# A 3x3 attention block over rows: the softmax exponential, its band loads, the store of x1 and the row preparation are put in another order

## The chip, the cores and the metric

One program on one core of a Trainium2 chip. The metric is the device time of one execution in microseconds (us); smaller is better. Engines go by their short names: PE (TensorE), DVE (VectorE), ACT (ScalarE), POOL (GpSimd), SP (SyncE, which here only issues transfers).

## The reference, cut to what matters

The input x is (4, 128, 128, 128): image, row, column, channel. Two layers follow one another.

```python
# layer 0
g   = groupnorm(x)                                  # 32 groups, per image
att = softmax(scale * (g @ w_qkv.T) in groups of 9) # 4 heads x 9 x 9 per pixel
v   = einsum('pij,bnpj->bnpi', w_v, 3x3 patches of g)
out = att @ v                                       # per head, 9 positions
y   = the 9 positions of out, added back where their patches lie (fold)
x1  = x + y @ w_proj.T
# layer 1
out = x1 + conv3x3(sign(batchnorm(groupnorm(x1))), sign(W) * mean|W|)
```

Layer 0's matrices are split in the kernel into a high and a low half-precision part; products use high x high, high x low and low x high.

## The kernel before

It runs in stages: weights are prepared, the statistics of x are summed (until about 170 us), then comes the main stage (about 170 to 2710 us), which computes x1 and its sums, and then the second layer (to 3075 us). The change touches the main stage alone.

The main stage goes through the 512 rows of the batch in 256 pairs. A step `s` is one pair; four steps (`u` = 0 to 3) make one turn of a loop. Each engine has its own `step(i, u)` and the engines meet at semaphores, so the order within an engine is written out by hand. Inside one step an engine works on pairs of different age: `valid(i, u, d)` and `place(i, u, d)` stand for pair `s + d`.

PE (L721) in a step: logits of the pair's first row, values group 0, projection of pair s-6 (`project`, L709), logits of the second row, values group 1, first half of the bands of pair s-4 (`bands`, L683), values group 2, transposes of x of pair s+2 (L645), second half of the bands. Values group 2 reads the pair ahead and so waits for `ends_done` of pair s+1; the projection waits for `fold_done`; the bands wait for `vt` (values) and `band` (attention weights), which come through DMA.

ACT (L773): high parts of values 0 and 1 (`values_hi`, L770), on odd u six of the thirteen loads of `band` (`load_bands`, L754; SP issues the other seven), the exponential (L784, needs `d_done` of both rows), high part 2, a copy of x (L792), the normalised rows `xf` (L797), the high part `a_s` of the attention weights (L802, needs `an`), `carry` (L806, needs `fold_done`).

DVE (L850): the row maxima and their subtraction for both rows (L820, L822), low parts of values 0 and 1 (`values_lo`, L847), x1 of pair s-6 (L869), the sum of the exponentials (L828, needs `e_done`), its reciprocal (L831; on u = 0 and 3 two short operations more, L837 and L840), low part 2, the fold of pair s-4 (L879, needs `y_done`).

POOL (L892): waits for `xf` of pair s+1, low part of the attention weights of pair s-1 (L902), high and low part of the prepared rows `xn` of pair s+1 (L905, L907), square of x1 of pair s-7 (L917), the ends of the prepared rows (L919, L920, which raise `ends_done`), the sum of x1 (L922), the normalised weights `an` of pair s (L927, needs the reciprocal), the sum of squares (L931).

SP (L623): waits for the bands of the step before, loads x of pair s+4, on even u writes the values to `vt` and the attention weights to a scratch in HBM (L603 to L612), on odd u issues seven loads of `band` (L620), and then waits for x1 of pair s-6 and stores it (L634 to L637).

Of the kernel before, what the change touches and what calls it, by code (L numbers as in the profile page):

```python
# [31 lines left out]
W = 128  # L32
# [6 lines left out]
JT = 13  # L39
# [140 lines left out]
def build_kernel(nc, x, w_qkv, w_v, w_proj, gamma, beta, w_bin, out):  # L180
# [24 lines left out]
    with ExitStack() as ctx:  # L205
# [22 lines left out]
        with ExitStack() as l0:  # L228
# [276 lines left out]
            with ExitStack() as c:  # L505
# [82 lines left out]
                with nc.Block() as block:  # L588
                    @block.sync
                    def _(sp):  # L590
# [32 lines left out]
                        def step(i, u):  # L623
                            s = 4 * i + u


                            after(sp, y_done, least(i, s - 4))
                            if valid(i, u, 4):
                                load_x(i, u, 4)
                            if u % 2 == 0 and valid(i, u, -1):  # L630
                                load_values(i, u)
                            if u % 2 == 1 and valid(i, u, -2):
                                load_bands(i, u)
                            if valid(i, u, -6):  # L634
                                slot, it = place(i, u, -6)
                                sp.wait_ge(x1_done, s - 5)
                                sp.dma_start(x1_d[bass.ds(2 * s - 12, 2)].rearrange("r w c -> w r c"), x1_s[:, slot]).then_inc(s_st[slot], 16)  # L637

                        run_steps(sp, step)
                        for k in range(4):  # L640
                            sp.wait_ge(s_st[k], 16 * IT)
# [111 lines left out]
                    def _(act):  # L753
                        def load_bands(i, u):  # L754
# [4 lines left out]
                            for j in range(1, JT, 2):  # L759
# [13 lines left out]
                        def step(i, u):  # L773
# [4 lines left out]
                            if u % 2 == 1 and valid(i, u, -2):  # L778
                                after(act, y_done, least(i, s - 4))
                                load_bands(i, u)  # L780
                            if valid(i, u, 0):
                                act.wait_ge(d_done, 2 * s + 2)
                                ep = e[:, u % 2].rearrange("p r x q -> p (r x q)")
                                act.activation(ep, ep, ACT.Exp, scale=exp_scale[:, 0:1]).then_inc(e_done, 1)  # L784
                            if valid(i, u, 2):
# [3 lines left out]
                            if valid(i, u, 0):  # L789
                                values_hi(i, u, 2)  # L790
                            if valid(i, u, 2):
# [16 lines left out]

                        run_steps(act, step)

                    @block.vector
                    def _(dve):
# [37 lines left out]
                        def step(i, u):  # L850
# [7 lines left out]
                            if valid(i, u, 0):  # L858
# [3 lines left out]
                                values_lo(i, u, 1)  # L862
                            if valid(i, u, -6):
# [6 lines left out]
                                                  x_keep[:, bass.ds(it % XR, 1), slot].rearrange("p a r c -> p (a r c)"), ALU.add).then_inc(x1_done, 1)  # L870
                            if valid(i, u, 0):
# [19 lines left out]
                    def _(pool):  # L891
                        def step(i, u):  # L892
                            s = 4 * i + u
                            if valid(i, u, 1):
                                slot, it = place(i, u, 1)
                                rows = xn[:, :, 2 * slot:2 * slot + 2]
                                xv = xf[:]
                                pool.wait_ge(xf_done, s + 2)
                                after(pool, v_done, 3 * s - 5)
                            if valid(i, u, -1):  # L900
                                pool.wait_ge(ahi_done, s)
                                pool.tensor_tensor(a_rows((u - 1) % 4, 1), an[:].rearrange("p r q (j c) -> p r (q j) c", c=DH),  # L902
                                                   a_rows((u - 1) % 4, 0), ALU.subtract).then_inc(alo_done, 1)
                            if valid(i, u, 1):
                                pool.tensor_copy(rows[:, 0, :, TILES:TILES + W], xv).then_inc(xhi_done, 1)  # L905
                                pool.wait_ge(xhi_done, s + 2)
                                pool.tensor_tensor(rows[:, 1, :, TILES:TILES + W], xv, rows[:, 0, :, TILES:TILES + W],  # L907
                                                   ALU.subtract).then_inc(xlo_done, 1)
                                pool.wait_ge(xlo_done, s + 2)
                            if valid(i, u, -7):  # L910
                                slot, it = place(i, u, -7)
                                img = it // IPI
                                pool.wait_ge(x1_done, s - 6)
                                after(pool, stat_done, s - 7)
                                x1p = x1_s[:, slot].rearrange("p r c -> p (r c)")
                                sum_p, sq_p = (t[:, bass.ds(img, 1), :].rearrange("p a c -> p (a c)") for t in (acc_sum, acc_sq))
                                pool.tensor_tensor(x1_sq[:], x1p, x1p, ALU.mult).then_inc(sq_done, 1)  # L917
                            if valid(i, u, 1):
                                pool.tensor_copy(rows[:, :, :, 0:TILES - 1], rows[:, :, :, W + 1:W + TILES]).then_inc(ends_done, 1)  # L919
                                pool.tensor_copy(rows[:, :, :, W + TILES + 1:XW], rows[:, :, :, TILES:2 * TILES - 1]).then_inc(ends_done, 1)  # L920
                            if valid(i, u, -7):
                                pool.tensor_tensor(sum_p, sum_p, x1p, ALU.add).then_inc(sq_done, 1)  # L922
# [7 lines left out]
                            if valid(i, u, -7):  # L930
                                pool.tensor_tensor(sq_p, sq_p, x1_sq[:], ALU.add).then_inc(stat_done, 1)  # L931

# [205 lines left out]
```

## Time and profile before

| | us |
|---|---|
| median of 3 runs | 3064.74 |
| lowest, highest | 3061.16, 3080.54 |
| the profiled execution | 3076.44 |
| its span, first to last instruction | 3074.7 |

| engine | busy share of the span |
|---|---|
| PE | 89% |
| DVE | 73% |
| POOL | 56% |
| ACT | 48% |

The share of busy time is a mean over all stages. Times in the rows further down count from the start of the span. A matmul starts before the one ahead of it has ended, so PE's starts are a better measure than its ends. Issuing a DMA is not counted as busy time of the engine that issues it, though the engine's next instruction stands behind it.

### The profile page before, as it was taken

The numbers are of one execution on the slowest core, as the hardware profiler recorded it, in microseconds if no ns is written. First come the engines' busy times: TensorE is split into PE (matmuls) and PEld (weight loads), VectorE is DVE, ScalarE is ACT, GpSimd is POOL, SyncE is SP. The second block draws the span as 40 slices with busy tenths as digits, with TensorE's granted clock in tenths as the row PEclk, the third lists the DMA queues.
The fourth block names the chain that finished last, engine by engine and source line by source line (L and its number), as shares of the span: only waits on it lengthen the run. The fifth ranks groups of instructions, "written<-read, shape, count | busy, mean of one in ns | idle before, by whom it ended". The sixth has DMA issues, their size and how long they took to land. (4 is left out here: it accounts for less than half of the span.)

```text
span 3074.7 us, 158542 instructions
## 1 busy us (share of the span) xinstructions
PE 2740.3 (89%) x64857; PEld 2476.0 (81%) x64857; DVE 2252.7 (73%) x3787; ACT 1480.3 (48%) x2220; POOL 1714.1 (56%) x2324
## 2 busy tenths in 40 slices
PE   7869999898999999899999899998889999959999
PEld 3368888887888888888888788888888888849998
DVE  9967777776777777677777677777677777738888
ACT  3445555554555555455555455555455555513332
POOL 2046666666666666666666666666666666620000
PEclk9989999999999999999999999999999999969999
DMA  6647777777677777677777777777777777737777
GB/s 233 222 135 213 217 219 219 218 217 218 198 220 223 219 217 223 200 220 218 218 216 216 199 224 217 217 220 214 209 215 223 220 217 217 215 109 209 220 220 200
DMA packets 629671, 650.83 MB, mean 212 GB/s; under 512 B 46560, under 2 KB 461220, under 8 KB 625064
## 3 DMA queue, kind: packets, MB, share of 16 engines
q1 hardware_dynamic: 553128, 602.74, 66.5%
q10 hardware_dynamic: 76032, 39.84, 5.3%
q8 instruction: 497, 8.14, 1.1%
q14 instruction: 14, 0.11, 0.0%
HBM read 188.34 MB, written 152.06 MB: 111 GB/s over the span
## 5 line engine op out<-in xcount | busy, mean ns | idle before, releaser
L668 PE MATMUL ps_v<-wv_h,xn 128*128 128x128 f16 x9216 | 913.6, 221 | 100.5 <-POOL xn L920 76.9
L702 PE MATMUL ps_y<-band,vt 117*64 117x45 f16 (+1 forms) x40960 | 873.2, 204 | 49.2 <-issue 47.0
L702 PEld LDWEIGHTS ps_y<-band,vt 117*64 117x64 f16 x40960 | 808.8, 117 | 116.3 <-issue 58.5
L770 ACT ACTIVATE v_s<-ps_v 128x768 f16<-128x768 f32 x768 | 619.5, 807 | 561.2 <-PE ps_v L668 559.8
L927 POOL TENSOR_TENSOR an<-e,ri 128x648 f32<-128x648 f32 x256 | 481.6, 1881 | 703.1 <-issue 549.3
L668 PEld LDWEIGHTS ps_v<-wv_h,xn 128*128 128x128 f16 x9216 | 740.8, 99 | 144.2 <-POOL xn L920 81.3
L668 PE MATMUL ps_v<-wv_l,xn 128*128 128x128 f16 x4608 | 821.6, 220 | 7.7 <-issue 7.7
L847 DVE TENSOR_TENSOR v_s<-ps_v,v_s 128x768 f16<-128x768 f32 x768 | 718.0, 948 | 91.0 <-ACT v_s L770 90.6
L820 DVE TENSOR_REDUCE mx<-ps_l 128x36 f32<-128x324 f32 x512 | 251.3, 491 | 319.4 <-PE ps_l L678 319.4
L668 PEld LDWEIGHTS ps_v<-wv_l,xn 128*128 128x128 f16 x4608 | 454.4, 99 | 29.4 <-issue 8.0
L902 POOL TENSOR_TENSOR a_s<-an,a_s 128x648 f16<-128x648 f32 x256 | 376.0, 1469 | 72.9 <-ACT a_s L802 71.0
L802 ACT ACTIVATE a_s<-an 128x648 f16<-128x648 f32 x256 | 190.3, 744 | 376.2 <-POOL an L927 376.2
L828 DVE TENSOR_REDUCE sm<-e 128x72 f32<-128x648 f32 x256 | 210.6, 823 | 201.5 <-ACT e L784 201.5
L717 PE MATMUL ps_m<-wp,y_s 128*128 128x128 f32 x2048 | 294.2, 287 | 62.7 <-DVE y_s L879 57.2
L784 ACT ACTIVATE e<-e,exp_scale 128x648 f32<-128x648 f32 x256 | 212.9, 832 | 257.1 <-issue 257.1
L678 PE MATMUL ps_l<-wq_h,xn 128*128 128x324 f16 x1024 | 302.5, 308 | 34.3 <-issue 14.2
L717 PEld LDWEIGHTS ps_m<-wp,y_s 128*128 128x128 f32 x2048 | 254.1, 195 | 77.7 <-issue 67.1
L1045 PE MATMUL ps_c<-wbin,xb 128*128 128x128 f16 x4512 | 273.2, 219 | 0.0
L822 DVE TENSOR_TENSOR e<-ps_l,mx 128x324 f32<-128x324 f32 x512 | 253.6, 495 | 17.6
L1045 PEld LDWEIGHTS ps_c<-wbin,xb 128*128 128x128 f16 x4512 | 258.0, 98 | 0.0
L879 DVE TENSOR_TENSOR y_s<-ps_y,carry 128x512 f32<-128x512 f32 x256 | 175.6, 686 | 92.0 <-PE ps_y L702 91.4
L1063 ACT ACTIVATE xb<-ps_t,sign 128x512 f16<-128x512 f32 x128 | 99.8, 781 | 215.3 <-PE ps_t L1029 215.2
(199 smaller groups left out, 3094.3 us busy)
## 6 DMA issues: line engine op xcount, KB each, us to landing
vt<-v_s SPq DMA_DIRECT2D x1024, 234.0 KB
a_scratch<-a_s SPq DMA_DIRECT2D x128, 648.0 KB, 5.8
vt<-v_s SPq DMA_DIRECT2D x256, 216.0 KB
band<-a_scratch SPq DMA_DIRECT2D x896, 50.6 KB
band<-a_scratch ACTq DMA_DIRECT2D x768, 50.6 KB
xc<-in_x SPq DMA_DIRECT2D x32, 1024.0 KB, 4.8
x_in<-in_x SPq DMA_DIRECT2D x256, 128.0 KB, 4.2
x_scratch<-x_s SPq DMA_DIRECT2D x256, 128.0 KB, 4.4
```

Source lines behind the costliest of these rows:

```text
L668: last = pe.matmul(ps_v[k][:, o:o + C], xn[:, a, row, TILES * dj:TILES * dj + W], wv[b][:, q * C:(q + 1) * C], start=n == 0, stop=n == 2)
L678: last = pe.matmul(ps_l[:, 0:LOG], xn[:, a, row, TILES:TILES + W], wq[b][:], start=n == 0, stop=n == 2)
L702: last = pe.matmul(o[:, col:col + hi - lo, r:r + 3], vt[0:KT, slot // 2, t, row, 64 * h:64 * h + 64], win[:, h, l, lo:hi, :], start=tile = ...
L717: last = pe.matmul(ps_m[:, r * C:(r + 1) * C], y_s[:, slot, a, off:off + W], wp[:, a, :], start=a == 0, stop=a == 1)
L770: act.activation(vp[:, :, :, 0, :], ps_v[(u + g) % 2][:, 0:768].rearrange("p (q h d) -> p q h d", q=3, d=HD), ACT.Copy).then_inc(vhi_done, 1)
L784: act.activation(ep, ep, ACT.Exp, scale=exp_scale[:, 0:1]).then_inc(e_done, 1)
L820: dve.tensor_reduce(mx[:, r, :], lv, AX.X, ALU.max).then_inc(mx_done, 1)
L822: dve.tensor_tensor(e[:, u % 2, r], lv, mx[:, r, :].unsqueeze(2).to_broadcast([P, NPH, K2]), ALU.subtract).then_inc(d_done, 1)
L847: dve.tensor_tensor(vp[:, :, :, 1, :], ps_v[(u + g) % 2][:, 0:768].rearrange("p (q h d) -> p q h d", q=3, d=HD), vp[:, :, :, 0, :], ALU.su ...
L902: pool.tensor_tensor(a_rows((u - 1) % 4, 1), an[:].rearrange("p r q (j c) -> p r (q j) c", c=DH), a_rows((u - 1) % 4, 0), ALU.subtract).th ...
L927: pool.tensor_tensor(an[:], e[:, u % 2].rearrange("p r x q -> p r q x"), ri[:, u % 2].unsqueeze(2).to_broadcast([P, 2, K2, NPH]), ALU.mult ...
L1045: last = pe.matmul(o, src[:, dj:dj + W], wbin[:, 3 * di + dj, :], start=di == 0 and dj == 0, stop=di == 2 and dj == 2)
```

## The change

Four edits, all in the main stage:

- SP no longer stores x1. ACT waits for x1 of pair s-6 and issues the store as the last thing of its step, behind `carry`; the final wait for these stores moves to ACT too.
- ACT's exponential stands directly behind high part 1. On odd u four of ACT's six `band` loads follow it, and the last two stand behind high part 2.
- DVE computes x1 between low part 0 and low part 1, not behind both.
- POOL's step begins with `an` and the sum of squares; the preparation of rows, the low part of the attention weights, the square and the sum of x1 follow, for pairs one further on than before (the blocks ahead of `an` in the listing above, with `valid(i, u, 1)`, `-1` and `-7`, are gone from there; the diff shows the new ones).

```diff
@@ SP step
-                            if valid(i, u, -6):
-                                slot, it = place(i, u, -6)
-                                sp.wait_ge(x1_done, s - 5)
-                                sp.dma_start(x1_d[bass.ds(2 * s - 12, 2)].rearrange("r w c -> w r c"), x1_s[:, slot]).then_inc(s_st[slot], 16)
 
                         run_steps(sp, step)
-                        for k in range(4):
-                            sp.wait_ge(s_st[k], 16 * IT)
@@ ACT load_bands and step
-                        def load_bands(i, u):
+                        def load_bands(i, u, cut):
...
-                            for j in range(1, JT, 2):
+                            for j in range(1, JT, 2)[cut]:
...
                                 values_hi(i, u, 0)
                                 values_hi(i, u, 1)
-                            if u % 2 == 1 and valid(i, u, -2):
-                                after(act, y_done, least(i, s - 4))
-                                load_bands(i, u)
-                            if valid(i, u, 0):
                                 act.wait_ge(d_done, 2 * s + 2)
                                 ep = e[:, u % 2].rearrange("p r x q -> p (r x q)")
                                 act.activation(ep, ep, ACT.Exp, scale=exp_scale[:, 0:1]).then_inc(e_done, 1)
+                            if u % 2 == 1 and valid(i, u, -2):
+                                after(act, y_done, least(i, s - 4))
+                                load_bands(i, u, slice(0, 4))
...
                             if valid(i, u, 0):
                                 values_hi(i, u, 2)
+                            if u % 2 == 1 and valid(i, u, -2):
+                                load_bands(i, u, slice(4, 6))
...
+                            if valid(i, u, -6):
+                                slot, it = place(i, u, -6)
+                                act.wait_ge(x1_done, s - 5)
+                                act.dma_start(x1_d[bass.ds(2 * s - 12, 2)].rearrange("r w c -> w r c"), x1_s[:, slot]).then_inc(s_st[slot], 16)
+
                         run_steps(act, step)
+                        for k in range(4):
+                            act.wait_ge(s_st[k], 16 * IT)
@@ DVE step
                                 values_lo(i, u, 0)
-                                values_lo(i, u, 1)
                             if valid(i, u, -6):
...
                                                   x_keep[:, bass.ds(it % XR, 1), slot].rearrange("p a r c -> p (a r c)"), ALU.add).then_inc(x1_done, 1)
+                            if valid(i, u, 0):
+                                values_lo(i, u, 1)
                             if valid(i, u, 0):
                                 softmax_sum(i, u)
@@ POOL step
                             if valid(i, u, -7):
+                                sq_p = acc_sq[:, bass.ds(img, 1), :].rearrange("p a c -> p (a c)")
                                 pool.wait_ge(sq_done, 2 * (s - 6))
                             if valid(i, u, 0):
                                 pool.wait_ge(r_done, s + 1)
...
                                                    ALU.mult).then_inc(an_done, 1)
                             if valid(i, u, -7):
                                 pool.tensor_tensor(sq_p, sq_p, x1_sq[:], ALU.add).then_inc(stat_done, 1)
+                            if valid(i, u, 2):
+                                pool.wait_ge(xf_done, s + 3)
+                                after(pool, v_done, 3 * s - 2)
+                            if valid(i, u, 0):
+                                pool.wait_ge(ahi_done, s + 1)
+                                pool.tensor_tensor(a_rows(u, 1), an[:].rearrange("p r q (j c) -> p r (q j) c", c=DH),
+                                                   a_rows(u, 0), ALU.subtract).then_inc(alo_done, 1)
+                            if valid(i, u, 2):
+                                pool.tensor_copy(rows[:, 0, :, TILES:TILES + W], xv).then_inc(xhi_done, 1)
...
+                            if valid(i, u, -6):
+                                pool.wait_ge(x1_done, s - 5)
+                                after(pool, stat_done, s - 6)
+                                pool.tensor_tensor(x1_sq[:], x1p, x1p, ALU.mult).then_inc(sq_done, 1)
+                            if valid(i, u, 2):
+                                pool.tensor_copy(rows[:, :, :, 0:TILES - 1], rows[:, :, :, W + 1:W + TILES]).then_inc(ends_done, 1)
+                                pool.tensor_copy(rows[:, :, :, W + TILES + 1:XW], rows[:, :, :, TILES:2 * TILES - 1]).then_inc(ends_done, 1)
+                            if valid(i, u, -6):
+                                pool.tensor_tensor(sum_p, sum_p, x1p, ALU.add).then_inc(sq_done, 1)
```

## Rows read from the trace of the kernel before

**Rows 1.** The page: the span of the profiled execution
```profile
span 3074.7 us, 158542 instructions
```
**Rows 2.** The line of the exponential: count, ns min/median/max, first and last start
```profile
L784 ACT ACTIVATE e<-e,exp_scale x256: 826/832/839, 174.9 to 2695.0; 128x648 f32<-128x648 f32 x128
```
**Rows 3.** Windows, one odd step (u=3) and the next: busy us by engine, PEclk, DMA share
```profile
984.56:993.25 8.69, 8.69 (x237) 8.14 (x233) 5.98 (x10) 5.12 (x8) 4.68 (x8) 1.00 0.78 213
993.25:1003.62 10.37, 8.97 (x238) 8.18 (x233) 8.56 (x17) 5.14 (x9) 8.22 (x10) 1.00 0.82 231
```
**Rows 4.** The waits, whole kernel: total us, times, longest
```profile
ACT e L784 <- issue: 257.1, 127, 3.6
DVE sm L828 <- ACT e L784: 201.5, 128, 3.5
...
PE ps_v L668 <- POOL xn L920: 76.9, 106, 2.6
...
PE ps_m L717 <- DVE y_s L879: 57.2, 68, 2.8
```
**Rows 5.** Groups by line, the bands on PE: busy, mean ns, idle before
```profile
L702 PE MATMUL ps_y<-band,vt 117*64 117x45 f16 (+1 forms) x40960 | 873.2, 204 | 49.2 <-issue 47.0 <-DMA band<-a_scratch 0.9 <-ACT carry L806 0.7
```
**Rows 6.** Timeline of PE in the two steps: start us, us, what, idle before
```profile
988.45 1.68 PE L702 MATMUL ps_y<-band,vt 117*64 117x39 f16 x80
...
995.44 1.15 PE L717 MATMUL ps_m<-wp,y_s 128*128 128x128 f32 x8 [0.60 <-DVE y_s L879]
...
1000.42 0.23 PE L668 MATMUL ps_v<-wv_h,xn 128*128 128x128 f16 x1 [0.81 <-POOL xn L920]
```
**Rows 7.** Timeline of ACT, the same two steps (ACTq: it issues DMAs)
```profile
988.56 0.81 ACT L770 ACTIVATE v_s<-ps_v 128x768 f16<-128x768 f32 x1 [1.55 <-PE ps_v L668]
988.62 2.32 ACTq L760 DMA_DIRECT2D band<-a_scratch  x6
991.06 0.84 ACT L784 ACTIVATE e<-e,exp_scale 128x648 f32<-128x648 f32 x1 [1.69 <-issue]
991.80 0.79 ACT L770 ACTIVATE v_s<-ps_v 128x768 f16<-128x768 f32 x1
...
996.44 0.58 ACT L806 ACTIVATE carry<-ps_y 128x512 f32<-128x512 f32 x1
996.92 0.80 ACT L770 ACTIVATE v_s<-ps_v 128x768 f16<-128x768 f32 x1
```
**Rows 8.** Timeline of DVE, the same two steps
```profile
988.49 1.87 DVE L847 TENSOR_TENSOR v_s<-ps_v,v_s 128x768 f16<-128x768 f32 x2
990.28 0.41 DVE L869 TENSOR_TENSOR x_s<-ps_m,x_keep 128x256 f32<-128x256 f32 x1
991.93 0.83 DVE L828 TENSOR_REDUCE sm<-e 128x72 f32<-128x648 f32 x1 [1.24 <-ACT e L784]
...
994.54 0.68 DVE L879 TENSOR_TENSOR y_s<-ps_y,carry 128x512 f32<-128x512 f32 x1
```
**Rows 9.** Timeline of POOL, the same two steps
```profile
993.90 1.86 POOL L927 TENSOR_TENSOR an<-e,ri 128x648 f32<-128x648 f32 x1 [4.12 <-issue]
...
1000.14 0.22 POOL L920 COPY xn<-xn 128x36 f16<-128x36 f16 x1
```
**Rows 10.** DMA queues from 994 to 996 us: ACT's queue
```profile
q10 hardware_dynamic: 41, 0.02, 4.9%
```
**Rows 11.** DMA issues by line, ns min/median/max: x1 store, ACT's band loads, SP's values
```profile
L637 SPq DMA_DIRECT2D x_scratch<-x_s x256: 373/411/1714, 234.9 to 2733.8; - x128
...
L760 ACTq DMA_DIRECT2D band<-a_scratch x768: 271/357/2032, 196.4 to 2711.9; - x192
...
L610 SPq DMA_DIRECT2D vt<-v_s x1280: 797/863/2182, 186.6 to 2709.3; - x183
```
**Rows 12.** Timeline of SP and ACT in the next odd step
```profile
1007.52 1.11 SPq L597 DMA_DIRECT2D x_in<-in_x  x1
...
1007.67 2.26 ACTq L760 DMA_DIRECT2D band<-a_scratch  x6
```

More of the change, by code:

```diff
@@ L893, in step @@
                             s = 4 * i + u
[L894 to L909, printed above, removed]
                             if valid(i, u, -7):
@@ L912, in step @@
                                 img = it // IPI
[L913 to L922, printed above, removed]
+                                sq_p = acc_sq[:, bass.ds(img, 1), :].rearrange("p a c -> p (a c)")
                                 pool.wait_ge(sq_done, 2 * (s - 6))
@@ L931, in step @@
                                 pool.tensor_tensor(sq_p, sq_p, x1_sq[:], ALU.add).then_inc(stat_done, 1)
+                            if valid(i, u, 2):
+                                slot, it = place(i, u, 2)
+                                rows = xn[:, :, 2 * slot:2 * slot + 2]
+                                xv = xf[:]
+                                pool.wait_ge(xf_done, s + 3)
[6 more added lines that the diff above has]
+                                pool.tensor_copy(rows[:, 0, :, TILES:TILES + W], xv).then_inc(xhi_done, 1)
+                                pool.wait_ge(xhi_done, s + 3)
+                                pool.tensor_tensor(rows[:, 1, :, TILES:TILES + W], xv, rows[:, 0, :, TILES:TILES + W],
+                                                   ALU.subtract).then_inc(xlo_done, 1)
+                                pool.wait_ge(xlo_done, s + 3)
+                            if valid(i, u, -6):
+                                slot, it = place(i, u, -6)
+                                img = it // IPI
+                                pool.wait_ge(x1_done, s - 5)
+                                after(pool, stat_done, s - 6)
+                                x1p = x1_s[:, slot].rearrange("p r c -> p (r c)")
+                                sum_p = acc_sum[:, bass.ds(img, 1), :].rearrange("p a c -> p (a c)")
+                                pool.tensor_tensor(x1_sq[:], x1p, x1p, ALU.mult).then_inc(sq_done, 1)
[4 more added lines that the diff above has]
+                                pool.tensor_tensor(sum_p, sum_p, x1p, ALU.add).then_inc(sq_done, 1)
                         run_steps(pool, step)
```

## The prediction, made before the changed kernel was run

> **What bounds the kernel now.** I first read the page for the span [rows 1]. The main stage is most of it: the exponential runs once a step, and its first and last start are 2520.1 us apart for 255 steps [rows 2], so a step takes 9.88 us on average.
>
> Then I laid windows over two neighbouring steps [rows 3]. The reader is to see that PE was busy for all of the first, which took 8.69 us, and that the second took 10.37 us at the same clock and with the same number of matmuls. So PE's own work is 8.69 us a step, and 256 x (9.88 - 8.69) = 305 us of the main stage are something else. PE is the engine to look at, and the question is who makes it wait.
>
> The view of waits answers [rows 4]. Two entries of PE stand out: 76.9 us for the ends of the prepared rows (POOL L920) ahead of the values, and 57.2 us for the fold (DVE L879) ahead of the projection. Together they are 134.1 us. The line groups add what this change can't touch, 47.0 us in which PE stood inside the bands with no releaser, and show that the bands waited only 0.9 us for their loads [rows 5].
>
> Last the timelines of one pair of steps, engine by engine. PE's two waits are both in the even step, 0.60 and 0.81 us [rows 6]. Followed back: on ACT six band loads are issued behind high part 1, for 2.32 us, and the exponential stands behind them: it starts at 991.06 though its input and its engine were free at 988.56 + 0.81 = 989.37 [rows 7]. DVE finished x1 at 990.69 and stood until 991.93 for the exponential [rows 8]. POOL's `an` stood 4.12 us and began at 993.90; behind it come `a_s`, the low part, the rows and their ends, finished at 1000.36, which released the values [rows 6, 9]. DVE's fold began late too, at 994.54 [rows 8], and released the projection. So both stalls have one origin, the exponential of the odd step, and the totals agree: 127 waits of the exponential, 128 of the sum behind it [rows 4], one per odd step.
>
> **The change part by part.**
>
> *Exponential ahead of the band loads.* In the pair shown it can start at 989.40, 1.66 us earlier, and end at 990.24. The sum on DVE then no longer waits for it but for DVE itself, which ends low part 1 and x1 at 990.69: it starts at 990.72 in place of 991.93, so 1.21 us of 1.24 are won [rows 8]. Over all odd steps that wait is 201.5 / 128 = 1.57 us [rows 4].
>
> What follows, with 1.21 us: the fold. The bands end at 993.25 [rows 3], and low part 2 needs high part 2, which starts at about 991.3 instead of 991.80; both leave DVE free for the fold at about 993.5 instead of 994.54, done at about 994.2. PE came to the projection 0.76 us before 995.44 (0.60 idle and about 0.16 of the usual overlap of matmuls), at 994.68 [rows 6]. That stall goes. Next the row ends: 1000.36 - 1.21 = 999.15. PE without the first stall is ready for values 2 at 993.25 + (988.45 - 984.56) + 1.6 of bands (1.68 less the overlap) = 998.74 [rows 3, 6]. So 0.4 us is left of 0.81. This pair is the worst kind, since u = 3 has DVE's two edge operations; an odd step u = 1 lacks them (about 0.4 us) and leaves nothing. The step after u = 0 has the edge operations as well, but the chain of u = 0 itself starts 0.76 us earlier on PE, which is about what PE gains, so I count nothing there.
>
> Sum of this edit: -134.1, and back come 64 x 0.4 = 26 us and, for odd steps whose issues run long, some 0.1 us in the other 192 steps = 19 us (an estimate from the spread of the issues, median 0.357, longest 2.03 us [rows 11]). Net -89 us. The two ends: nothing comes back and PE also sheds the 0.16 us of lost overlap at its waits, -134 - 20 = -155; or the POOL chain is 0.3 us longer per step than I drew it and 77 us more come back, -12.
>
> *Band loads cut in four and two.* The four cost 4 x 0.39 = 1.5 us from 989.46, so until 991.0; high part 2 could not start before PE's values 2 end, near 991.2. The last two are issued while high part 2 runs (0.79 us). Cover lost, each would cost 0.39 us a time. Behind them stand the copy of x, `xf` and `a_s`, and `a_s` waits for `an` anyway. The data: now the last packets of ACT's queue run just past 994 [rows 10], about 3.3 us behind the last issue at 990.94. Then the last issue is at 992.1 and the data is there at 995.4; PE wants it 3.89 us into the even step, at 997.1 [rows 3, 6]. There are 1.7 us to spare: 0 us.
>
> *x1 store on ACT.* 256 issues. ACT's sequencer issues while the engine works: in the pair the band loads began 0.06 us after high part 1 started [rows 7]. The store so lies under `carry` (0.58 us) and costs SP's median 0.411 us [rows 7, 11]; its wait for x1 is met since DVE finishes x1 at 990.69 [rows 8] and `carry` starts at 996.44. Behind it stands high part 0, which started 0.48 us after `carry` [rows 7]. 0 us; if the issue took the longest seen on SP, 1.71 us, high part 0 would be 1.2 us late, but `carry` itself comes up to 1.2 us earlier now, so even that is mostly covered. Both ends: 0 and, uncovered, 0.41 x 256 = 105 us. I take 0, as the row with the overlap is nearest.
>
> ACT's issues are not held up by SP's: at 1007.52 SP stood 1.11 us in one issue, while ACT began at 1007.67 and got six out in 2.26 us, 0.38 each, as in the pair before [rows 12, 7]. The Trainium skill, page "Perfetto Trace Analysis", section "DMA Instruction — HWDGE (DVE, Sync)", has the descriptor generator locked for exclusive use by an issue. By that rule the store would stand behind a value transfer of SP, 0.863 us at the median [rows 11], and high part 0 would be about 0.4 us late; by the row it is not, and by either the sum stays, as `carry` has moved up by more.
>
> *SP without the store.* SP issues 0.41 us less a step and no longer waits for x1, so its seven band loads and the values start earlier. PE waited 0.9 us for loads in all [rows 5], so this is worth 0 to 1 us. The Trainium skill, "DMA: Bandwidth & Descriptors", section "Issuing engines are not separate DMA queues", says that issuing from another engine saves only the sequencer's issue time; by it too this edit moves no data faster.
>
> *x1 between the low parts.* The same 0.41 us in another place. It can only help where low part 1 waits for ACT; x1 is read by POOL a step later. 0 us.
>
> *POOL's step turned.* Written out over the steps, the order is the same: `an`, squares, then rows of the pair two ahead, low part, square, ends, sum, `an`. With s replaced by s - 1 the waits are the same numbers. Only the loop's jump moves, from ahead of the low part to ahead of `an`, where POOL stands idle anyway (4.12 us [rows 9]). 0 us.
>
> The sum against the profiled execution: 3076.4 - 89 = 2987. It lay 11.7 us above the median of the runs, so the median becomes 2976 us.
>
> **The rivals.**
>
> *Better than drawn (2890).* All steps become like the clean one, with PE's stray gaps left: 9.88 - 9.2 = 0.68 us x 256 = 174 us. For it: the wait on the exponential is 1.57 us on average, more than in my pair. Against: DVE's own queue then ends last.
>
> *The stall stays on POOL (3053).* Behind `an` lie 6.5 us of a fixed chain on ACT and POOL (993.90 to 1000.36 [rows 9]) and ahead of it DVE's work; if the lap through them is 0.3 us a step longer than PE's, PE waits for the row ends in every step. For it: my margins are 0 to 0.4 us. Against: the 8.69 us step ran with no wait.
>
> *Slower (3104).* The store blocks ACT. Place: between `carry` and high part 0; it decides once the issue takes longer than `carry` (0.58) and the 1.2 us won, 1.8 us; at 2.3 us on average it costs 0.5 x 256 = 128 us and turns -89 into +39. For it: ACT's issues have reached 2.03 us [rows 11]. Against: the median is 0.36.
>
> *The exponential doesn't move.* It also waits for `d_done`; that came before 988.49, when low part 0 started [rows 8]. Practically excluded.
>
> **How the numbers follow.** Chances: the forecast 0.56, better 0.14, stall stays on POOL 0.20, slower 0.06, anything else 0.04. The forecast's own range is 2940 to 3020. For 8 in 10 I go part of the way into both neighbours: 2910 to 3045. About 1% (31 us) is what a measurement of this kernel can tell from no change. Faster by over 1% (below 3034): forecast, better and a little of the third, 0.80; within 1%: 0.14; slower: 0.06.
>
> **What would show it.** Right: the exponential's wait with no releaser gone from 257 us to a few; DVE's sum waiting less than 40 us for it; PE's waits for L920 and the fold from 134 to about 45 us, the rest of them in u = 0; a mean step near 9.5 us. Wrong: high part 0 starting behind a long store issue; PE waiting for `band`; the wait on the row ends in every step; or the gaps inside the bands growing by what the waits lost.

## The result and the profile after

| | before | after |
|---|---|---|
| median of 20 runs, us | 3067.2 | 3053.85 |
| lowest, highest | 3056.87, 3084.62 | 3028.45, 3077.97 |
| span of the profiled execution | 3074.7 | 3052.9 |

The ratio, which is that of the means without one slow run of the kernel after, is 0.9943, with a 95% interval of 0.992 to 0.9967: faster by 0.6%, some 17 us, where 89 us were forecast. A second session gave 0.993 (0.9904 to 0.9955).

The line of the exponential in the kernel after, as [rows 2]:

```profile
L774 ACT ACTIVATE e<-e,exp_scale x256: 825/827/835, 176.0 to 2671.5; 128x648 f32<-128x648 f32 x128
```

A step now takes (2671.5 - 176.0) / 255 = 9.79 us, against 9.88 before. The waits of the whole kernel, which answer to [rows 4]:

```profile
PE ps_y L696 <- issue: 112.4, 112, 2.9
PE ps_y L696 <- DMA band<-a_scratch: 36.6, 30, 3.4
PE ps_v L662 <- issue: 30.9, 35, 2.0
PE ps_l L672 <- issue: 27.1, 11, 6.2
...
PE ps_v L662 <- POOL xn L936: 7.2, 17, 2.2
```

Two more of the kernel before belong to them:

```profile
PE ps_v L668 <- issue: 28.4, 30, 2.3
PE ps_l L678 <- issue: 14.2, 9, 4.7
```

And some groups of the page (busy, mean ns, idle before and what ended it), the first one as [rows 5]:

```profile
L696 PE MATMUL ps_y<-band,vt 117*64 117x45 f16 (+1 forms) x40960 | 877.6, 205 | 149.4 <-issue 112.4
...
L711 PE MATMUL ps_m<-wp,y_s 128*128 128x128 f32 x2048 | 292.6, 287 | 6.5 <-DVE y_s L882 4.1
...
L774 ACT ACTIVATE e<-e,exp_scale 128x648 f32<-128x648 f32 x256 | 211.9, 828 | 0.0
L830 DVE TENSOR_REDUCE sm<-e 128x72 f32<-128x648 f32 x256 | 209.5, 818 | 1.2 <-ACT e L774 1.2
```

The reader is to see two things. All that the exponential's edit was to remove is gone: ACT's 257 us ahead of the exponential are 0, DVE's 201.5 us for it are 1.2, PE's 76.9 us for the row ends are 7.2 and its 57.2 us for the fold are 4.1. And nearly all of it has come back on the same engine. PE's idle time ahead of the bands' matmuls has gone from 49.2 to 149.4 us, 36.6 us of it put down to the `band` loads, where they were 0.9 us before. It has come back where the old waits had stood, too: of the bands' gaps without releaser, those in even steps have grown from 18 to 77 us, those in odd steps are 21 and 19 us (worked out over some 230 steps of the trace; the 77 us are of both kinds told apart below).

One odd step (from 1293.75) and the even one behind it (from 1302.44) show the new order. ACT, where the exponential now starts 4.70 us into the step, and SP:

```profile
1297.75 0.81 ACT L764 ACTIVATE v_s<-ps_v 128x768 f16<-128x768 f32 x1 [1.55 <-PE ps_v L662]
...
1298.45 0.83 ACT L774 ACTIVATE e<-e,exp_scale 128x648 f32<-128x648 f32 x1
...
1300.46 0.65 ACTq L754 DMA_DIRECT2D band<-a_scratch  x2
...
1303.78 0.41 ACTq L807 DMA_DIRECT2D x_scratch<-x_s  x1
1304.28 0.58 ACT L801 ACTIVATE carry<-ps_y 128x512 f32<-128x512 f32 x1
1304.76 0.80 ACT L764 ACTIVATE v_s<-ps_v 128x768 f16<-128x768 f32 x1
```
```profile
1298.48 3.17 SPq L620 DMA_DIRECT2D band<-a_scratch  x7
...
1303.26 3.87 SPq L610 DMA_DIRECT2D vt<-v_s  x4
```

PE's timeline in the even step:

```profile
1307.93 1.66 PE L696 MATMUL ps_y<-band,vt 117*64 117x39 f16 x80 [1.54 <-DMA band<-a_scratch]
```

SP's last band load had been issued by 1301.65, and PE stood for its data until 1307.93. So 6.3 us lay between issue and use here; I had drawn 3.3. This is one of the long ones: over the whole trace the loads' last report comes 4.7 us behind the last issue at the median (4.5 in the kernel before).

The rest of the new idle time has no releaser, and it is of two kinds. From 300 to 2600 us 21 such gaps, 25 us together, stand ahead of the first matmul of a group of bands, and all but two of them end 0.09 us behind a report of a `band` load: these are waits for the loads too, which the view of waits does not name. So late `band` data costs the kernel after some 60 us and not 36.6. In the kernel before there is one such gap, of 0.2 us.

The second kind stands inside the groups. What it is can be seen at PE's longest such gap, on PE's timeline and in the DMA queues of the same microseconds (424 to 426.5, then 426.5 to 428):

```profile
429.38 0.85 PE L696 MATMUL ps_y<-band,vt 117*64 117x45 f16 x24 [2.83 <-issue]
```
```profile
q1 hardware_dynamic: 264, 0.84, 91.0%
...
q1 hardware_dynamic: 201, 0.38, 75.2%
q8 instruction: 1, 0.02, 3.7%
```

PE stood from 426.55, one matmul into a group. The queue that carries instructions moved nothing while the values' loads filled the DMA engines to 91%, then one block of 16 KB (426.92 to 427.80), and 1.6 us behind its end PE went on. Worked out over all packets of the trace: of 98 gaps over 0.2 us inside the groups of bands and values (steps 16 to 243), the middle 80% ended 1.3 to 1.6 us after such a block did. In the kernel before it is the same for 76 gaps, though blocks come only every 5 us. These gaps were 56 us together before and 96 us after, inside the groups alone. I read them as PE standing for late instructions; no run changed the instructions themselves, so this rests on the times of the blocks and on the runs with less traffic below. Why 1.3 us and more lie between block and start is not shown.

### The profile page after: what moved, and what is told of

Its sections match the earlier page's. It is cut to its first block and busy times, and to the rows that moved or that the text cites. A ratio compares the mean times of both kernels' runs of the same rounds, so it can differ in the third digit from the quotient of the medians.

```text
span 3052.9 us, 158543 instructions
## 1 busy us (share of the span) xinstructions
PE 2741.3 (90%) x64857; PEld 2487.9 (81%) x64857; DVE 2254.7 (74%) x3787; ACT 1495.8 (49%) x2220; POOL 1715.7 (56%) x2324
## 5 line engine op out<-in xcount | busy, mean ns | idle before, releaser
L696 PE MATMUL ps_y<-band,vt 117*64 117x45 f16 (+1 forms) x40960 | 877.6, 205 | 149.4 <-issue 112.4
L662 PE MATMUL ps_v<-wv_h,xn 128*128 128x128 f16 x9216 | 924.2, 222 | 34.9 <-issue 24.5
L662 PE MATMUL ps_v<-wv_l,xn 128*128 128x128 f16 x4608 | 830.1, 221 | 6.6 <-issue 6.5
L849 DVE TENSOR_TENSOR v_s<-ps_v,v_s 128x768 f16<-128x768 f32 x768 | 730.0, 951 | 116.6 <-ACT v_s L764 109.3
L662 PEld LDWEIGHTS ps_v<-wv_h,xn 128*128 128x128 f16 x9216 | 746.8, 99 | 63.4 <-issue 21.8
L672 PE MATMUL ps_l<-wq_h,xn 128*128 128x324 f16 x1024 | 304.2, 310 | 33.2 <-issue 27.1
L801 ACT ACTIVATE carry<-ps_y 128x512 f32<-128x512 f32 x256 | 150.0, 586 | 113.7 <-DVE y_s L882 113.2
## 6 DMA issues: line engine op xcount, KB each, us to landing
band<-a_scratch SPq DMA_DIRECT2D x896, 50.6 KB
band<-a_scratch ACTq DMA_DIRECT2D x768, 50.6 KB
```

The lines of the kernel that those rows point to most:

```text
L662: last = pe.matmul(ps_v[k][:, o:o + C], xn[:, a, row, TILES * dj:TILES * dj + W], wv[b][:, q * C:(q + 1) * C], start=n == 0, stop=n == 2)
L672: last = pe.matmul(ps_l[:, 0:LOG], xn[:, a, row, TILES:TILES + W], wq[b][:], start=n == 0, stop=n == 2)
L696: last = pe.matmul(o[:, col:col + hi - lo, r:r + 3], vt[0:KT, slot // 2, t, row, 64 * h:64 * h + 64], win[:, h, l, lo:hi, :], start=tile = ...
L849: dve.tensor_tensor(vp[:, :, :, 1, :], ps_v[(u + g) % 2][:, 0:768].rearrange("p (q h d) -> p q h d", q=3, d=HD), vp[:, :, :, 0, :], ALU.su ...
```

## The experiments

Ratios are to the kernel before, run on the same chip in the same session.

**exp_only: the exponential's edit alone.** In the kernel before, `load_bands` (all six) is moved behind the exponential; nothing else.

```diff
-                            if u % 2 == 1 and valid(i, u, -2):
-                                after(act, y_done, least(i, s - 4))
-                                load_bands(i, u)
                             if valid(i, u, 0):
                                 act.wait_ge(d_done, 2 * s + 2)
...
                                 act.activation(ep, ep, ACT.Exp, scale=exp_scale[:, 0:1]).then_inc(e_done, 1)
+                            if u % 2 == 1 and valid(i, u, -2):
+                                after(act, y_done, least(i, s - 4))
+                                load_bands(i, u)
```

> The kernel before, with one edit: the exponential stands ahead of all six band loads of ScalarE. Theory A (the waits on POOL and on the fold came from the late exponential; what came in their place is late DMA data, band loads and PE's instructions): PE's waits for the row ends (76.9 us before) and for the fold (57.2 us) fall to under 20 us together, as they did with the whole change (about 8 us); in their place PE waits for the bands' loads and inside the bands, and the time is 0 to 1% below before. Theory B (the store of x1 on ScalarE and the late last two loads cost what the exponential won): without them this kernel is 2.5 to 3.5% faster than before, near the 89 us that were forecast.

Measured 3032.77 us, ratio 0.9856 (0.9823 to 0.9889). Its waits:

```profile
PE ps_y L702 <- issue: 101.7, 105, 3.8
PE ps_v L668 <- issue: 35.3, 42, 2.8
PE ps_y L702 <- DMA band<-a_scratch: 21.9, 23, 2.6
...
PE ps_v L668 <- POOL xn L920: 10.2, 20, 2.6
...
PE ps_m L717 <- DVE y_s L879: 8.3, 12, 1.2
```

The exchange of waits that theory A names takes place with this edit alone: 134 us fall to 18.5, and 76 us without releaser or for loads (47.0 + 28.4 and the 0.9 us) become 159. But the time fell by 1.4%, more than A's 0 to 1% and less than B's 2.5 to 3.5%. So A holds for the larger part and B has a share: the other edits cost something.

**six_loads: the changed kernel, all six loads behind the exponential.**

```diff
-                                load_bands(i, u, slice(0, 4))
+                                load_bands(i, u, slice(0, 6))
...
-                            if u % 2 == 1 and valid(i, u, -2):
-                                load_bands(i, u, slice(4, 6))
```

> The changed kernel, with all six band loads of ScalarE right behind the exponential, none behind high part 2. Theory A1 (the last two loads, issued about 0.9 us later than before, are what PE waits for at the start of the bands in even steps, 36.6 us put down to the band loads and some 25 us with no releaser): this wait falls under 15 us, and the time falls by 20 to 60 us against the changed kernel. Theory A2 (the loads are late because the transfers as a whole are, SyncE's seven as much as ScalarE's six): the wait stays above 30 us and the time within 15 us of the changed kernel.

Measured 3049.83 us, 0.9917 (0.9886 to 0.9948). The wait for the loads is 32.0 us against 36.6. That is A2: the cut into four and two is not the main thing that makes the data late. It may have a part: with the gaps at the first matmul of a group counted in, the wait is 42 us here and 61 in the changed kernel, and the times (0.9917, and 0.9943 and 0.993) don't tell the two apart.

**store_sp: the changed kernel with the store back on SP,** as its last issue of a step, as before.

> The changed kernel, with the store of x1 back as SyncE's last issue of a step. Theory A: the store's place decides little, as what it costs is DMA time, not issue time; SyncE's issues fill its step, so its band loads come 0.3 to 1 us later and PE waits somewhat longer for them: within 1% of the changed kernel, rather slower. Theory B (the store on ScalarE costs): faster than the changed kernel by 1% or more, with high part 0 starting earlier.

3041.1 us, 0.9869 (0.9831 to 0.9907): not to be told from exp_only, though POOL's turn, x1 between the low parts and the cut are all in it. Theory B holds, A falls. So these three together are worth nothing that can be told, and what the changed kernel lacks against exp_only lies with the store. They were not run one by one.

**after_half: half of the values' bytes left out** in the changed kernel. It leaves out two of the four rows in each load of the values and clears `vt` as a whole once at the start, so x1 is wrong: it tells of time alone.

```diff
-                        for k in (0, TILES - 1):
+                        for k in range(TILES):
                             pool.memset(vt[:, :, k].rearrange("p s r c -> p s (r c)").bitcast(U32), 0).then_inc(s_cst, 1)
...
-                                sp.dma_start(vt[K2 * j0:K2 * j1, half, t].rearrange("k r c -> k (r c)"),
-                                             v_s[p0:p0 + TILES * (j1 - j0 - 1) + 1:TILES, half].rearrange("j q r c -> j q (r c)")
+                                sp.dma_start(vt[K2 * j0:K2 * j1, half, t, 0:2].rearrange("k r c -> k (r c)"),
+                                             v_s[p0:p0 + TILES * (j1 - j0 - 1) + 1:TILES, half, :, 0:2].rearrange("j q r c -> j q (r c)")
```

> The changed kernel with half of the bytes of each load of the values left out (two of four rows in each; the same number of transfers and pieces, half the length, so about 28% less traffic in the main stage; the second layer's input is wrong for it). Theory A (PE now waits for DMA: its band loads and its own instructions arrive late because the DMA engines are busy): the waits at the start of the bands vanish, the gaps inside matmul groups with no releaser fall from 106 us (bands and values) to under 40 us, and the time falls by 100 us or more, to 2900 to 2960 us. Theory C (the gaps are a fixed cost of fetching instructions, whatever the traffic): the gaps stay near 100 us, only the wait for the bands' loads goes, and the time falls by 60 us at most.

2858.56 us, 0.9283 (0.9244 to 0.9322). Its waits:

```profile
PE ps_v L662 <- POOL xn L936: 14.2, 39, 2.6
...
PE ps_y L696 <- issue: 11.7, 20, 1.7
...
PE ps_v L662 <- issue: 10.8, 20, 1.9
...
PE ps_y L696 <- DMA band<-a_scratch: 5.7, 11, 1.2
```

The gaps without releaser fell from 143 (112.4 + 30.9) to 22.5 us and the wait for loads from 36.6 to 5.7, and the time went below the bottom of A's range. C falls: the gaps depend on the traffic.

**before_half: the same half left out of the kernel before.** The same lines.

> The kernel before, with the same half of the values' bytes left out as in after_half (second layer's input wrong). Control for it. Theory A: only what the kernel before loses to DMA comes back, some 65 to 85 us of gaps inside the matmul groups; the waits on POOL's row ends and on the fold (134 us) stay or grow, so the time is 2960 to 3000 us, 0.965 to 0.975 of before, and the difference to after_half is 100 us or more: with DMA out of the way the exponential's edit is worth what was forecast for it. Theory C (the traffic costs the same in both kernels and the change is worth 0.6% whatever the traffic): 0.93 to 0.94 of before, within 30 us of after_half.

2989.49 us, 0.972 (0.9688 to 0.9752).

```profile
PE ps_v L668 <- POOL xn L920: 96.8, 124, 2.2
PE ps_m L717 <- DVE y_s L879: 47.0, 67, 2.1
...
PE ps_y L702 <- issue: 8.2, 11, 3.0
PE ps_v L668 <- issue: 8.0, 15, 1.2
```

As A has it: only the 75 us of gaps go (to 16), the waits on POOL and the fold stay at 144 us. This is the pair that settles the case. With the DMA engines relieved, the change is worth 2989.5 - 2858.6 = 131 us (4.4%; the two ran in different sessions, and their ratios to before give 0.9283 / 0.972 = 0.955, the same within the noise); with the full traffic 0.6%. The mean DMA share from 300 to 2500 us was 0.75 before, 0.76 after, 0.58 and 0.60 in the two halved kernels (PEclk, DMA share and GB/s at the end of each line: before, after, before_half, after_half):

```profile
300.00:2500.00 2200.00, 1990.34 (x51477) 1830.74 (x51472) 1582.49 (x2774) 1136.18 (x1776) 1471.03 (x1998) 0.99 0.75 216
...
300.00:2500.00 2200.00, 2004.97 (x51895) 1854.91 (x51889) 1596.23 (x2798) 1158.72 (x1790) 1483.46 (x2015) 0.98 0.76 218
...
300.00:2500.00 2200.00, 2038.14 (x53320) 1882.74 (x53319) 1637.32 (x2873) 1176.31 (x1840) 1525.45 (x2070) 0.99 0.58 162
...
300.00:2500.00 2200.00, 2138.03 (x56462) 1988.00 (x56459) 1727.92 (x3025) 1235.75 (x1935) 1612.19 (x2184) 0.99 0.60 172
```

**store_only: the store alone moved to ACT,** in the kernel before.

```diff
@@ SP
-                            if valid(i, u, -6):
-                                slot, it = place(i, u, -6)
-                                sp.wait_ge(x1_done, s - 5)
-                                sp.dma_start(x1_d[bass.ds(2 * s - 12, 2)].rearrange("r w c -> w r c"), x1_s[:, slot]).then_inc(s_st[slot], 16)
@@ ACT, end of the step
+                            if valid(i, u, -6):
+                                slot, it = place(i, u, -6)
+                                act.wait_ge(x1_done, s - 5)
+                                act.dma_start(x1_d[bass.ds(2 * s - 12, 2)].rearrange("r w c -> w r c"), x1_s[:, slot]).then_inc(s_st[slot], 16)
```

> The kernel before, with one edit: the store of x1 issued by ScalarE at the end of its step. Theory S1 (the store beside the values' loads, on a queue of its own, takes DMA time from PE's instructions and the rest, and costs about 20 us by itself): 0.3 to 1% slower than before. Theory S2 (it matters only where DMA sets the pace, not here, where PE waits for POOL and the fold): within 0.3% of before. Theory S3 (SyncE gains time): faster.

3103.22 us, 1.0091 (1.0064 to 1.0118): slower, by what S1 said. S2 and S3 fall. The exponential's wait rose from 257.1 to 278.8 us.

**exp_store: exp_only and the store on ACT.**

> exp_only plus the store of x1 on ScalarE; against the changed kernel it lacks the cut of the band loads, x1 between the low parts and POOL's turn. If the store is what makes the changed kernel slower than exp_only (3053 against 3033 us, 0.9943 against 0.9856 of before), this one comes out near 0.993. If it is one of the other edits, near 0.986.

3050.37 us, 0.9908 (0.9878 to 0.9937). Nearer to the 0.993 of the store, and about the changed kernel's own time, though its interval just touches exp_only's.

**exp_seven: exp_only with seven loads on ACT and six on SP.**

> exp_only, with ScalarE issuing seven band loads behind the exponential and SyncE six. The last band data of SyncE's queue now lands about 1 us behind ScalarE's and is wanted at about that time. If the balance of the queues matters, PE's wait at the start of the bands (17 us with the loads named, 18 us with no releaser) falls below 15 us and the time by 10 to 25 us against exp_only. If the DMA engines as a whole are late, nothing changes within 0.3%.

3034.68 us, 0.9864 (0.9834 to 0.9894): no change. PE's wait with the loads named was 19.2 us against 21.9. Seven against six on the two queues does not matter.

**store_even, store_odd: which of the two stores costs.** In the kernel before, the block of store_only stands on ACT under `u % 2 == 0` or `u % 2 == 1`, and stays on SP for the other steps.

> The kernel before, with the store of x1 of even steps alone on ScalarE. That is the store which stands on SyncE right ahead of the next odd step's load of x and seven band loads. Theory K (the loss of store_only comes from SyncE reaching its band loads earlier, so that they run beside ScalarE's six, these take longer to issue and the exponential behind them starts later): the wait of the exponential rises from 257 to about 275 to 280 us as in store_only, and the time is 0.5 to 1% above before. Theory L (it is the store's data on ScalarE's queue, in either step): half of it, 0.3 to 0.6%, and the wait of the exponential rises by 10 us.

3081.41 us, 1.0038 (1.0018 to 1.0058).

> The kernel before, with the store of x1 of odd steps alone on ScalarE; on SyncE it stood behind the band loads. Theory K: the wait of the exponential stays at 250 to 262 us and the time within 0.3% of before. Theory L: 0.3 to 0.6% above before, as store_even.

3098.9 us, 1.0095 (1.0072 to 1.0119). Theory K had it the other way round and falls. L fits the even store (0.4%) and not the odd one, which alone costs as much as both together in store_only. The exponential's wait was 264.3 and 263.6 us in the two; K's 275 to 280 for the even store did not come.

**store_mid: store_odd, with ACT's store right behind the exponential.**

```diff
                                 act.activation(ep, ep, ACT.Exp, scale=exp_scale[:, 0:1]).then_inc(e_done, 1)
+                            if u % 2 == 1 and valid(i, u, -6):
+                                slot, it = place(i, u, -6)
+                                act.wait_ge(x1_done, s - 5)
+                                act.dma_start(x1_d[bass.ds(2 * s - 12, 2)].rearrange("r w c -> w r c"), x1_s[:, slot]).then_inc(s_st[slot], 16)
```

> store_odd, with ScalarE's store of odd steps moved from the end of the step to right behind the exponential, about where SyncE issued it in the kernel before (7 us into the step, not 12 us). Theory M (the store costs at the end of the step because its data then falls into the stretch in which SyncE's value loads fill the DMA engines): the loss of 0.95% goes, time within 0.3% of before. Theory N (it is ScalarE's queue, or a band load made late, whatever the moment): 0.6 to 1% above before as in store_odd.

3086.5 us, 1.0024 (1.0005 to 1.0044). Same store, same queue, 5 us earlier in the step, and three quarters of the loss are gone (0.95% to 0.24%, the two in different sessions): M, and N falls. So it is the moment for the most part; a loss of 0.24% is left. That the 128 KB at the end of an odd step hurt by falling in with the values' loads of the next step (SP's `vt` at 1303.26 beside ACT's store at 1303.78 above) is the likely reason, but it was not tested by itself.

**early_bands: band data made to arrive earlier.** exp_only, with ACT issuing four loads behind high part 0 and four behind the exponential, SP the other five.

```diff
                                 values_hi(i, u, 0)
+                            if u % 2 == 1 and valid(i, u, -2):
+                                after(act, y_done, least(i, s - 4))
+                                load_bands(i, u, (1, 3, 5, 7))
+                            if valid(i, u, 0):
                                 values_hi(i, u, 1)
...
-                                load_bands(i, u)
+                                load_bands(i, u, (9, 11, 10, 12))
@@ SP
-                            for j in range(0, JT, 2):
+                            for j in range(0, JT - 4, 2):
```

> exp_only, with ScalarE issuing four band loads behind high part 0, where it stands about 1.5 us for PE, and four behind the exponential; SyncE issues the other five. If late band data is a good part of what is left (PE's wait at the start of the bands, 35 us in exp_only), that wait goes under 10 us and the time is 10 to 30 us below exp_only, 0.976 to 0.983 of before. If the DMA engines as a whole set the pace, PE's gaps for instructions grow by what the wait loses and it stays at 0.983 to 0.989.

2999.57 us, 0.9784 (0.9758 to 0.981). Better than both kernels, and the first of the two expectations holds: the DMA share is 0.76 as in exp_only, yet the gaps did not grow by what the wait for the loads lost. At the same traffic it matters when the loads run.

```profile
PE ps_y L702 <- issue: 54.0, 70, 2.2
PE ps_m L652 <- DVE x_s L872: 42.4, 65, 1.6
...
PE ps_v L668 <- issue: 23.0, 31, 2.4
PE ps_v L668 <- POOL xn L923: 21.0, 40, 2.6
```

PE's wait for the band loads, with the gaps at the first matmul of a group counted in, is some 5 us here where it was some 37 in exp_only. The gaps inside the groups have gone from 98 to 59 us. A new wait has come: the transposes wait 42.4 us for x1, as high part 1, low part 1 and x1 of odd steps come later.

**early_x1: early_bands, with x1 between the low parts,** the change's own edit on DVE.

> early_bands, with x1 on DVE between the two low parts, as in the change. In early_bands PE waited 42 us at its transposes for x1, since the high part 1 of odd steps comes later and low part 1 and x1 stand behind it; its gaps for instructions were 60 us inside bands and values against 97 us in exp_only. Theory A (budget: where PE waits for another engine its instructions catch up, and once that wait goes the gaps come back): the wait for x1 goes under 10 us, the gaps rise by 15 us or more, and the time falls by 0 to 20 us against early_bands, 0.972 to 0.978 of before. Theory D (the gaps are down for good, because the band loads now run at another time): the gaps stay near 60 us and the time falls by the whole 40 us, 0.964 to 0.968.

3001.53 us, 0.9764 (0.9733 to 0.9794), not to be told from early_bands.

```profile
PE ps_y L702 <- issue: 70.3, 89, 2.3
PE ps_v L668 <- issue: 28.4, 31, 2.0
PE ps_v L668 <- POOL xn L923: 26.5, 51, 2.6
...
PE ps_y L702 <- DMA band<-a_scratch: 9.8, 7, 4.3
```

The 42.4 us for x1 are gone, and 77 us of gaps without releaser have become 99, with the loads and the row ends up as well. D's time (0.964 to 0.968) and its steady gaps both fail; what A forecast came. The edit removes a real wait here, and about half of it is back as gaps. But A is not the whole account either: the gaps stay under the 137 us of exp_only, where there was no wait for x1 either, so a part of what early_bands won on them is won for good by loading the bands at another time.

**after_again: the changed kernel in the session of store_even, store_odd and early_bands.**

> The changed kernel again, on one chip with the three above, as an anchor between the sessions: 0.992 to 0.997 of before, PE's gaps with no releaser in bands and values 90 to 145 us, its wait for band loads 25 to 40 us.

3047.93 us, 0.993 (0.9904 to 0.9955); gaps of 121.2 + 22.3 = 143.5 us, loads 35.4 us.

## Why the prediction was wrong

**The cause and the chain: right.** One late exponential lay behind both of PE's waits; exp_only takes both away by itself. They fell from 134 to 11 us, further than the 45 I had kept. PE being held by other things is not the main reason for that: in after_half, where it hardly is, the row ends still cost only 14.2 us.

**"the two waits ... are 134.1 us", to be won but for 45: the step that failed.** I took PE's time without these two waits to be its own work plus the 47.0 us that "this change can't touch", and let nothing of what was won come back in another place. The profile had both signs that it was not so: a DMA share of 0.78 and 0.82 in the two steps of [rows 3], and a second kind of gap in [rows 5]. While PE stood for POOL or the fold, its instructions were fetched and the band data landed. Without the waits that cover is gone. Of 123 us removed, 68 us are back as gaps without releaser in bands and values (75.4 to 143.3) and 36 us as waits for band loads: 104 us in the profiled executions, in place of the 45 us that the sum let come back. What is left, 19 us, is most of the 21.8 us by which the span fell. (The 27.1 us without releaser ahead of the logits are not new, though they were 14.2 before: all idle time there is 34.3 us before and 33.2 after, and for 12.7 us of it the view names POOL before and nobody after.)

```profile
L678 PE MATMUL ps_l<-wq_h,xn 128*128 128x324 f16 x1024 | 302.5, 308 | 34.3 <-issue 14.2
...
L672 PE MATMUL ps_l<-wq_h,xn 128*128 128x324 f16 x1024 | 304.2, 310 | 33.2 <-issue 27.1
```

By kind, 40 of the 68 us are gaps inside the groups, for instructions as I read them, and some 25 are band loads that the view does not name. before_half against after_half shows that it takes the traffic.

**"There are 1.7 us to spare: 0 us": wrong.** I read the end of ACT's queue, [rows 10], and not SP's seven loads, which share the engines and end later. Worked out over the trace of the kernel before, the last band data of an odd step was reported 12.3 to 12.6 us after the step's start (medians of u = 1 and u = 3); PE at full pace wants it at 8.69 + 3.89 = 12.6. There was no margin but PE's stalls in the next step, and after the change the data came at 13.2 to 13.4. The cut is not the main reason: in exp_only, with all six loads together, the data came at 13.1 to 13.5.

**"x1 store on ACT. 0 us": wrong in size, right in mechanism for what it weighed.** The issue lasts 0.41 us and is over before high part 0 (1303.78 and 1304.76 above), and SP's issues do not hold it up: from 300 to 2600 us 149 of the 235 stores on ACT began and ended inside one single issue of SP and took 0.42 us, as the others did, and SP's value issues took 0.85 us with an issue of ACT beside them and without. The Trainium skill, page "Perfetto Trace Analysis", section "DMA Instruction — HWDGE (DVE, Sync)", has the descriptor generator locked for exclusive use by one issue; between these two engines the trace shows no such waiting, and the measurement decides. But I priced only the issue and not the moment of the data. With the issue moved to the end of ACT's step the store costs 0.9% in the kernel before and 0.5 to 0.7% in kernels with the exponential moved.

**"SP without the store ... 0 to 1 us", "x1 between the low parts ... 0", "POOL's step turned ... 0":** nothing speaks against them; store_sp has the last two and can't be told from exp_only. The first was never run without the store on ACT.

**The signs.** The prediction named "PE waiting for `band`" and "the gaps inside the bands growing by what the waits lost" as what would show it wrong. Both came. The rival "the stall stays on POOL" had about the time (3053), by luck: the wait for the row ends, which it wanted in every step, fell to 7.2 us.

**Open.** Which engine pays for the store in store_odd is not pinned down. PE's waits there (row ends 76.5, fold 60.4, gaps 51.6 + 32.3) are 11 us above those of before together, and the kernel is 29 us slower (26 us in the profiled execution). Its loss lies in the even steps (10.63 us on average against 10.43 before; the odd ones 9.40 and 9.41), but so does that of store_even (10.59), which puts the store elsewhere, so this does not tell what is in the way.

## What to carry to other kernels

A wait that is removed gives its time only if nothing else has used it as cover. Before you price one, list what goes on during it (transfers in flight, instructions being fetched) and ask when each is wanted once the engine no longer stops; at a DMA share near 0.8 the cheapest test is to halve a transfer in both kernels. A store has a moment as well as an issue cost: put it where the queues are thin, whichever engine issues it.

## What was not expected of the hardware

- Instructions come through the DMA engines in blocks of 16 KB, about one every 5 us here (460 blocks from 260 to 2650 us in the kernel before), and PE starts again 1.3 to 1.6 us after a late block has ended. At a DMA share of 0.76 this cost 96 us inside the groups of bands and values, at 0.60 some 15 us.
- The same 128 KB store, moved from SP to ACT, costs 0.95% or 0.24%, depending on a shift of 5 us inside a 19 us period.
- From the issue of the last 50.6 KB band load to its use lay 6.3 us in a stretch where SP and ACT had both queued loads of 576-byte pieces; from issue to report the median was 4.7 us.
